# LayerNorm, linear attention and FP4 feed-forward on 8 cores: biases and x1 placed in PSUM, query tables as input, new orders

**Profile.** The page is one execution under the profiler, slowest core; times in us unless marked ns, Lnnn a source line. Parts: engine busy times, 40 slices in busy tenths (PEclk is TensorE's granted clock), DMA queues, the critical chain, the costliest instruction groups (busy, mean ns, idle before and its releaser), DMA issues.

```text
span 41.1 us, 833 instructions; the slowest of 8 cores (39.9 to 41.1 us)
## 1 busy us (share of the span) xinstructions
PE 35.7 (87%) x252; PEld 27.4 (67%) x252; DVE 29.6 (72%) x93; ACT 21.6 (52%) x62; POOL 13.5 (33%) x36
## 2 busy tenths in 40 slices
PE   1999999799999999989997259999996999999700
PEld 1246834388999989869994058674636679999500
DVE  1818962081997679999499967899999999875400
ACT  2920000494868406546589999859196484260000
POOL 3731680000001899960663037004640403000000
PEclk9999999999999999999999999999999999999998
DMA  0092898730000000000000000000000000012031
GB/s 0 30 243 77 226 247 258 221 116 3 0 0 0 0 0 0 0 0 0 8 16 0 0 0 0 0 0 8 0 0 0 16 0 0 0 57 71 0 86 42
DMA packets 2262, 1.77 MB, mean 43 GB/s; under 512 B 209, under 2 KB 2258, under 8 KB 2258
## 3 DMA queue, kind: packets, MB, share of 16 engines
q1 hardware_dynamic: 1968, 1.51, 12.8%
q10 hardware_dynamic: 290, 0.21, 2.6%
HBM read 1.46 MB, written 0.26 MB: 42 GB/s over the span
## 4 chain that ended last, share of the span: by engine, by line
PE 69%; ACT 8%; DVE 7%; issue 5%; POOL 3%; DVEq 0%; ACTq 0%
PE bank L824 8%; PE bank L1021 8%; PE bank L845 7%; PE bank L853 4%; PE bank L942 4%; PE bank L929 3%; PE bank L983 3%; PE bank L993 3%; PE bank L864 3%; ACT silu L744 3%; PE bank L880 3%; DVE x L418 3%; DVE w_t L425 3%; PE bank L936 2%; PE bank L934 2%
## 5 line engine op out<-in xcount | busy, mean ns | idle before, releaser
L929 PE MATMUL bank<-floor_row,const-bfloat16-1.0 128*128 128x384 bf16 (+1 forms) x9 | 2.8, 316 | 1.5 <-DVE w_t L425 1.2
L604 POOL COPY h_wide<-h_amax 128x352 f32<-128x352 f32 x4 | 1.9, 478 | 6.5 <-DVE h_amax L464 6.5
L824 PE MATMUL bank<-const-bfloat16-1.0 128*128 128x512 bf16 x7 | 3.1, 627 | 0.8 <-PEq L1137 0.8
L668 ACT COPY xn_t<-bank 128x256 f32<-128x256 f32 x2 | 0.7, 367 | 5.5 <-PE bank L839 5.5
L1021 PE MATMUL bank<-w_t,hq_t 128*128 128x128 f32 x24 | 3.4, 290 | 0.0
L993 PE MATMUL bank<-w_t,xq_t 128*128 128x352 f32 x8 | 3.1, 466 | 0.0
L1021 PEld LDWEIGHTS bank<-w_t,hq_t 128*128 128x128 f32 x24 | 3.0, 191 | 0.1
L845 PE MATMUL bank<-bias_rows,ones 128*128 128x512 f32 x4 | 3.0, 900 | 0.0
L335 DVE TENSOR_REDUCE w_amax<-w_ffn 128x24 f32<-128x384 f32 x3 | 1.6, 551 | 2.0 <-DMA w_ffn<-in_w_ffn 2.0
L983 PE MATMUL bank<-w_t,xq_t 128*128 128x352 f32 x8 | 3.0, 472 | 0.0
L753 ACT ACTIVATE h_scale_t<-bank 128x384 f32<-128x384 f32 x4 | 2.0, 489 | 1.4 <-PE bank L942 1.4
(11 more groups left out here) (131 smaller groups left out, 109.7 us busy)
## 6 DMA issues: line engine op xcount, KB each, us to landing
w_ffn<-in_w_ffn SPq DMA_DIRECT2D x3, 192.0 KB, 5.9
x_in<-in_x SPq DMA_DIRECT2D x2, 128.0 KB, 2.4
rope<-in_rope SPq DMA_DIRECT2D x1, 256.0 KB, 5.8
out<-y SPq DMA_DIRECT2D x4, 64.0 KB, 1.6
w_kv<-in_w_kv ACTq DMA_DIRECT2D x1, 128.0 KB, 3.5
rows<-in_rows SPq DMA_DIRECT2D x1, 128.0 KB, 5.7
pack<-in_pack ACTq DMA_DIRECT2D x1, 80.5 KB, 4.9
bias_rows<-in_bias_row ACTq DMA_DIRECT2D x1, 1.0 KB
```

The lines of the kernel that those rows point to most:

```text
L824: nc.tensor.matmul(to[:, :], nc.const_aps.tensor(1.0, [P, P], BF16), nc.const_aps.tensor(1.0, [P, 512], BF16), start=True, stop=True)
L929: nc.tensor.matmul(to[:, 0:n], nc.const_aps.tensor(1.0, [P, P], BF16), floor_row[:, 0:n], start=True, stop=False, skip_group_check=True)
```

**Timings so far.**

| | before |
|---|---|
| median of 3 runs | 42.84 us (42.72 to 43.83) |
| the profiled execution: its time / its span | 42.86 us / 41.1 us |
| TensorE products busy | 35.7 us, 87% |
| VectorE (DVE) busy | 29.6 us, 72% |
| ScalarE (ACT) busy | 21.6 us, 52% |
| GpSimd (POOL) busy | 13.5 us, 33% |
| granted TensorE clock | 1.000 on seven cores, 0.996 on the slowest |
| moved by DMA | 1.77 MB |

**Computes.**

```python
# per batch: x (512, 128); 16 heads of 8 channels; hidden size 352
a = layernorm(x)
q = gelu(a @ Wq.T + bq) + 0.21;  k = gelu(a @ Wk.T + bk) + 0.21;  v = a @ Wv.T + bv
z  = 1 / (q_head . mean_over_tokens(k_head) + 1e-6)
kv = rope(k)^T v / n;   att = (rope(q) @ kv) * z          # per head
x1 = x + layernorm(att + a) * gamma + beta
b  = layernorm(x1)
h  = silu(fp4(b) @ fp4(w_gate).T) * (fp4(b) @ fp4(w_up).T)
out = x1 + fp4(h) @ fp4(w_down).T     # fp4: blocks of 16, scale max|.|/6, to the E2M1 grid
```

**Modification.**

- ScalarE copies the key and value biases into PSUM ahead of the projections, from a bias row that a DMA spreads over all partitions (128 KB in place of 1 KB); the float32 bias products of TensorE go. Two more unread products mark those banks and the warm-up count goes from 7 to 8.
- The query tables come from memory with channels on partitions (512 KB); TensorE's eight table transposes go. The queries over their denominator stay in PSUM.
- All loads but the second half of x are issued by SyncE, w_kv, bias and pack ahead of the key table.
- The floor product of each rounding is issued apart from, and ahead of, the products that wait for the squares.
- ScalarE places x1 in PSUM ahead of the down products and copies the result out; VectorE's last additions go.
- The order of operations changes on every engine; the Silu table is loaded by ScalarE after the queries.

```diff
-WARM_UP = 7
+WARM_UP = 8
...
+        q_tables = sb("q_tables", [P, 2, TOKENS])
...
-            for j in range(PAIRS):
-                sp.dma_start(pair(x_in, j), pair(x_rows, j)).then_inc(x_loaded[j], 16)
+            sp.dma_start(pair(x_in, 0), pair(x_rows, 0)).then_inc(x_loaded[0], 16)
+            sp.dma_start(w_kv[:, :], w_kv_in).then_inc(w_kv_loaded, 16)
+            sp.dma_start(bias_rows[:, :], bias_row_in.partition_broadcast(P)).then_inc(bias_row_loaded, 16)
+            sp.dma_start(pack[:, :], pack_in).then_inc(pack_loaded, 16)
             sp.dma_start(odd_table, rope_in).then_inc(rope_loaded, 16)
             for a in range(3):
                 sp.dma_start(w_ffn[:, a], w_ffn_in[:, a]).then_inc(ffn_loaded[a], 16)
+            sp.dma_start(q_tables[:, :, :], q_tables_in).then_inc(q_tables_loaded, 16)
             sp.dma_start(rows[:, :], rows_in.partition_broadcast(P)).then_inc(rows_loaded, 16)
...
-                nc.vector.scalar_tensor_tensor(out=flat(pair(q_z, j)), in0=flat(pair(q_t, j)), scalar=QK_SHIFT,
+                nc.vector.scalar_tensor_tensor(out=z_bank[j][:, 0:PAIR * P], in0=flat(pair(q_t, j)), scalar=QK_SHIFT,
                                                in1=z_bank[j][:, 0:PAIR * P],
                                                op0=ALU.add, op1=ALU.mult).then_inc(q_z_done, 1)
-            def rotate_queries(to, table_bank, done, j):
+            def rotate_queries(to, side, done, j):
                 dve.wait_ge(q_z_done, j + 1)
-                dve.wait_ge(tables_turned, 1)
-                nc.vector.tensor_tensor(flat(pair(to, j)), flat(pair(q_z, j)), table_bank[:, PAIR * P * j:PAIR * P * (j + 1)],
+                dve.wait_ge(q_tables_loaded, 16)
+                nc.vector.tensor_tensor(flat(pair(to, j)), z_bank[j][:, 0:PAIR * P], q_tables[:, side, PAIR * P * j:PAIR * P * (j + 1)],
                                         ALU.mult).then_inc(done, 1)
...
-            def outputs(t):
-                dve.wait_ge(down_product, t + 1)
-                nc.vector.tensor_tensor(y[:, t, :], down_bank[t][:, 0:P], x1[:, t, :], ALU.add).then_inc(y_done, 1)
-            def zero_bias_rows():
-                nc.vector.memset(bias_rows[:, :], 0.0).then_inc(bias_rows_zeroed, 1)
...
-            zero_bias_rows()
             set_constants()
             in_stats(0)
...
             weight_amax(GATE)
             weight_amax(UP)
+            place_eps(0)
             rope_keys(0)
+            place_eps(1)
+            rope_keys(1)
             weight_amax(DOWN)
-            rope_keys(1)
             key_heads()
-            place_eps(0)
-            place_eps(1)
             weight_scales()
             place_eps(2)
...
             mask_heads()
             invert_denominators(1)
+            queries_over_den(0)
             widen_z(1)
-            queries_over_den(0)
             even_queries(0)
             odd_queries(0)
...
             even_queries(1)
             odd_queries(1)
+            weight_values(GATE)
             times_gamma(0)
             times_gamma(1)
             add_attention(0)
             add_attention(1)
-            weight_values(GATE)
-            x1_amax(0)
             times_gamma(2)
             times_gamma(3)
+            x1_amax(0)
             add_attention(2)
-            add_attention(3)
             x1_ratio(0)
             weight_values(UP)
+            add_attention(3)
+            weight_values(DOWN)
+            x1_values(0)
             x1_amax(1)
-            x1_values(0)
-            weight_values(DOWN)
             x1_ratio(1)
             hidden(0)
...
             hidden(3)
             hidden_amax(3)
+            hidden_values(1)
             hidden_inverse(3)
-            hidden_values(1)
             hidden_ratio(3)
-            outputs(0)
-            outputs(1)
             hidden_values(2)
             hidden_values(3)
-            outputs(2)
-            outputs(3)
...
+            set_pads()
+            make_identity()
             set_power()
-            make_identity()
-            set_pads()
+            make_centring()
+            make_head_mask()
             in_rstds(0)
             in_rstds(1)
-            make_centring()
             weight_below()
...
             def start_loads():
-                act.wait_ge(bias_rows_zeroed, 1)
-                act.dma_start(bias_rows[0:1, :], bias_row_in).then_inc(bias_row_loaded, 16)
-                act.dma_start(w_kv[:, :], w_kv_in).then_inc(w_kv_loaded, 16)
-                act.dma_start(pack[:, :], pack_in).then_inc(pack_loaded, 16)
+                act.dma_start(pair(x_in, 1), pair(x_rows, 1)).then_inc(x_loaded[1], 16)
+            def place_biases(j):
+                act.wait_ge(bias_row_loaded, 16)
+                act.wait_ge(warm, 1)
+                nc.scalar.copy(key_value_bank[j][:, :].rearrange("p (t c) -> p t c", t=PAIR),
+                               bias_rows[:, :].unsqueeze(1).to_broadcast([P, PAIR, 2 * P])).then_inc(biases_placed, 1)
+            def place_x1(t):
+                act.wait_ge(x1_done, t + 1)
+                if t < PAIRS:
+                    act.wait_ge(silu_done, t + 3)
+                else:
+                    act.wait_ge(h_done, t + 1)
+                nc.scalar.copy(down_bank[t][:, 0:P], x1[:, t, :]).then_inc(x1_placed, 1)
+            def outputs(t):
+                act.wait_ge(down_product, t + 1)
+                nc.scalar.copy(y[:, t, :], down_bank[t][:, 0:P]).then_inc(y_done, 1)
+            start_loads()
             load_gelu()
-            start_loads()
+            lifts()
+            place_biases(0)
+            place_biases(1)
             keep_xn(0)
-            lifts()
             keep_xn(1)
             negative_sines()
+            values(0)
             keys(0)
+            keys(1)
+            values(1)
             queries(0)
-            keys(1)
-            values(0)
-            values(1)
             queries(1)
+            load_silu()
             widen_weight(GATE)
             widen_weight(UP)
             widen_weight(DOWN)
+            weight_square(GATE)
             keep_kv()
-            weight_square(GATE)
             weight_square(UP)
+            weight_square(DOWN)
             weight_scale_t(GATE)
             res_variance(0)
...
             centre_x1(0)
             centre_x1(1)
-            weight_square(DOWN)
             weight_scale_t(UP)
             weight_scale_t(DOWN)
             centre_x1(2)
+            x1_square(0)
+            x1_scale_t(0)
             centre_x1(3)
             x1_variance(0)
-            x1_square(0)
-            x1_scale_t(0)
             x1_variance(1)
-            load_silu()
+            x1_variance(2)
             silu_of(0)
             x1_square(1)
             x1_scale_t(1)
-            x1_variance(2)
             silu_of(1)
             x1_variance(3)
+            hidden_square(0)
             silu_of(2)
+            silu_of(3)
+            hidden_square(1)
             hidden_scale_t(0)
-            hidden_square(0)
-            hidden_square(1)
+            place_x1(0)
             hidden_scale_t(1)
-            silu_of(3)
+            place_x1(1)
+            place_x1(2)
             hidden_square(2)
             hidden_scale_t(2)
             hidden_square(3)
             hidden_scale_t(3)
+            outputs(0)
+            outputs(1)
+            place_x1(3)
+            outputs(2)
+            outputs(3)
         @block.tensor
         def _(pe):
-            def keep_warm(n, to=warm_bank):
+            def unread_product(to):
+                return nc.tensor.matmul(to[:, :], nc.const_aps.tensor(1.0, [P, P], BF16),
+                                        nc.const_aps.tensor(1.0, [P, 512], BF16), start=True, stop=True)
+            def mark_key_value_banks():
+                unread_product(key_value_bank[0])
+                unread_product(key_value_bank[1]).then_inc(warm, 1)
+            def keep_warm(n):
                 for _ in range(n):
-                    nc.tensor.matmul(to[:, :], nc.const_aps.tensor(1.0, [P, P], BF16),
-                                     nc.const_aps.tensor(1.0, [P, 512], BF16), start=True, stop=True)
-            def turn_tables():
-                pe.wait_ge(identity_done, 1)
-                pe.wait_ge(rope_done, 1)
-                for table, to in ((even_table, even_bank), (odd_table, odd_bank)):
-                    for t in range(TILES):
-                        last = nc.tensor.transpose(to[:, t * P:(t + 1) * P], table[:, t, :], identity[:, :])
-                last.then_inc(tables_turned, 1)
+                    unread_product(warm_bank)
...
-            def bias_keys_values(j):
-                pe.wait_ge(vector_consts, 1)
-                pe.wait_ge(bias_row_loaded, 16)
-                nc.tensor.matmul(key_value_bank[j][:, :], ones[:, :],
-                                 bias_rows[:, :].unsqueeze(1).to_broadcast([P, PAIR, 2 * P]),
-                                 start=True, stop=False, skip_group_check=True)
```

(110 more changed lines are left out.)

1 line of the change is left out of this document (removed).

**Outcome.** The kernel now needs 10.2% more time.

The changed kernel took 47.25 us (median of 5 runs, 47.18 to 47.54) against 42.84 us before: the ratio is 1.102, 95% interval 1.097 to 1.108. It is slower by a tenth, where 40.3 us was forecast. In some executions of most kernels here the cores of one die run longer at a lower recorded clock: medians are over all executions and ratios leave these out, the profiled one of the changed kernel (47.18 us) is among them, and its three executions without it took 47.25 to 47.54 us.

What follows compares the result with a forecast made beforehand. TensorE's queue was taken to bound the first 8 us, VectorE the middle; 1.1 + 0.4 + 0.5 + 0.4 + 0.3 = 2.7 us took 42.84 to 40.1, less 0.2 us of gain for unforeseen waits: 40.3 us, between 39.0 and 41.7.

Steps and rivals of the forecast that it cites:

- the copy should start near 6.7 us, a gain of 1.1 us: Start: without TensorE's bias products, ScalarE's transposed copy, before at 7.76 us, starts near 6.7 us; gain 1.1 us.
- strongest way to the other side: Start: spread bias row and 512 KB table delay weights and key table, stalling ScalarE and VectorE; 43.8 us, chance slower 0.05.
- Gain of 1.1 us at the start, carried on past the weights' loads: Start to key rotation: the 1.1 us is kept although VectorE waits for feed-forward weights, now behind 127 KB more.
- 0.4 us from the order around the widening, and from the table transposes that go: Middle, VectorE: second reciprocals' widening (1.51 us) no longer ahead of first query product, table transposes gone; 0.4 us.
- 0.5 us from filling the wait for the reciprocal root: Middle, VectorE: gate weight values fill its 0.56 us wait for the reciprocal root; 0.5 us.
- 0.4 us ahead of the feed-forward: Ahead of first x1 values: down weight values fill VectorE's 0.44 us wait, earlier Silu table spares ScalarE a stall; 0.4 us.
- 0.3 us at the end: End: floor product (0.33 us) leaves the path, last rounding no longer stands behind both down products; 0.3 us.

**Why the prediction was wrong.**

**The main cause.** The change loads the key and value biases by a transfer that reads one 1 KB row for all 128 partitions, on every core, and ScalarE copies them into PSUM before it touches the transposed input. The load landed 4.0 to 7.8 us after issue (w_kv, as many bytes and just ahead of it in the queue, took 2.8 us on the slowest core), and ScalarE, in order, held the transposed input behind it until 10.60 us. With the row lying in memory 128 times, and nothing else changed, the load took 3.7 to 4.6 us and the profiled execution 43.48 us instead of 47.18 us; of the three further runs of that kernel one took 43.0 us and two took 46.0 and 48.8 us. With the biases brought in by TensorE's products again and all else as changed, the kernel took 44.89 us, and the two cores whose products ran in 1.89 us were back at the spans of the kernel before (40.6 and 40.7 us). With the 512 KB of query tables held back until the weights had landed it stayed at 46.81 us, so their bytes are not the cause. With the bias part alone put into the kernel before, that one rose from 43.14 to 48.55 us, there mostly because the spread load made the second half of x late. Taking the load out and putting it in both point to it.

About 2 us of the loss on a late core is TensorE's clock: on the slowest core it stood idle from 7.1 to 11.1 us, the granted clock fell to the lower of its two levels (1.2 GHz), and the eight projections took 3.75 us instead of 1.97 us. With 16 filling products in that hole the projections took 1.97 us at the granted clock of 1.00 and a core with rows as late 43.5 us instead of 45.5 us; the kernel took 46.29 us, so the clock alone is not the cause. The Trainium skill, TensorE: Matmul & The Clock Gate, section "What's actually happening", says that throttled is the default and activity releases it; the traces agree, with the granted clock at 0.50 behind the hole and at 1.00 with the hole filled.

**The step that failed: "the copy should start near 6.7 us, a gain of 1.1 us".** This is ScalarE's copy of the first transposed input, which the projections wait for. Its start was reckoned with a bias row that comes "behind w_kv in one queue", and nothing was put down for the load being slow of itself. The copy started at 6.75 to 10.60 us. A smaller miss in the same step: each of the two bias copies ahead of it was taken as long as a copy of 0.37 us, and the two took 1.11 us. The prediction named this mechanism as its strongest way to the other side, the spread row holding ScalarE ahead of the copy, and priced it at 43.8 us with a chance of 0.05. That wait is the one that came; the time went 3.5 us beyond the price. The load on the late cores (7.8 us) was slower than any on the page before (5.9 us), and the clock, which the prediction doesn't speak of, made the stretch behind the wait slower too: from the first key rotation to the first rotated queries the cores took 8.10 us in the median, against 7.07 us with the row full in memory.

**What was left without that load.** The kernel with the row full in memory shows what the other terms were worth. Medians over the eight cores of one execution each, us, worked out from the timelines (the last row up to the end of the last output copy); behind the first rotated queries the changed kernel itself gives the same three values (3.11, 5.40 and 12.63):

| stretch (the second contains the first; each later one starts where the one above ends) | before | row full in memory | won | predicted |
|---|---|---|---|---|
| start to first projection | 8.18 | 7.47 | 0.71 | |
| start to first key rotation | 9.71 | 10.56 | -0.85 | 1.1 |
| to first rotated queries | 7.08 | 7.07 | 0.0 | 0.4 |
| to first x1 | 3.02 | 3.12 | -0.1 | 0.5 |
| to first silu | 5.75 | 5.40 | 0.35 | 0.4 |
| to last output | 13.04 | 12.63 | 0.4 | 0.3 |

- *Gain of 1.1 us at the start, carried on past the weights' loads.* It was read from one core, whose transposed copy began at 7.76 us; over the eight cores before it was 6.24 to 7.76 us, so most had less to win. And what the shorter path won by the projection was lost at the key rotation: the gate and up weights stand behind more bytes, VectorE takes their maxima before it rotates keys, and on the slowest core of that kernel it had the second weight at 11.11 us only. With the rotation put ahead of the maxima that kernel took 44.53 us: the maxima then stood on VectorE's path (8.2 us from the first rotation to the first rotated queries instead of 7.07 us), and the clock dipped on five of eight cores.
- *0.4 us from the order around the widening, and from the table transposes that go.* It failed. In the kernel before, the head mask is made late on GpSimd, and so the first widening of the reciprocals runs clear of GpSimd's weight ratios. With the mask made early they start at once, and the first widening runs beside them. Before, and with the row full in memory (core 5 of each):

```profile
13.89 0.36 DVE L376 COPY wide_z<-z 128x128 f32<-128x128 f32 x2
...
14.46 2.43 POOL L593 TENSOR_TENSOR w_ratio<-w_ffn,w_below 128x384 f32<-128x384 f32 x3
```

```profile
13.21 2.44 POOL L585 TENSOR_TENSOR w_ratio<-w_ffn,w_below 128x384 f32<-128x384 f32 x3
13.37 1.55 DVE L380 COPY wide_z<-z 128x128 f32<-128x128 f32 x2
...
15.79 1.29 DVE L380 COPY wide_z<-z 128x128 f32<-128x128 f32 x2
```

  The same two copies took 0.36 us and 1.55 us. The second widening took 1.51 us before and 1.29 us now, and it still stands ahead of the first rotated queries (17.00 us): the new order moves only the queries over their denominator in front of it. That the collision of the first widening took the 0.4 us is read from the traces and was not tried by itself. The Trainium skill, GPSIMD Engine Reference, section "1. Specifications", says that GpSimd's SBUF interfaces are shared with VectorE, with contention for VectorE instructions in a 2-port performance mode or with two SBUF inputs. These copies have one input, and they took longer beside GpSimd's products; no run shows in which mode they ran.
- *0.5 us from filling the wait for the reciprocal root, and 0.4 us ahead of the feed-forward.* Together they gave 0.26 us of 0.9: from the first rotated queries to the first silu it took 8.77 us before and 8.51 us with the row full in memory. The gate weight values (0.55 us) moved from behind the first x1 to ahead of it, so the first of the two stretches grew by 0.1 us and the second shrank by 0.35 us; that the second comes near its 0.4 us is luck. The wait for the root is gone, but VectorE stood 0.38 us ahead of the first x1 even so, behind its own products with gamma.
- *0.3 us at the end.* The stretch that holds it, from the first silu on, won 0.4 us, and the floor of the last rounding ran ahead of the down products, as expected. How much of the 0.4 us is the floor isn't shown.

So the rest of the change is worth about 0.65 us behind the key rotation, by the medians of one execution each, and loses 0.85 us ahead of it. The kernel before held 42.8 to 43.6 us in those runs, the one with full rows 43.0 us at best.

**What to carry to other kernels.**

Before a product on TensorE is replaced by a copy of another engine, price the load that feeds the copy as a load of its own kind, and put no in-order engine's first critical work behind it: here a row of 1 KB, spread, took up to 7.8 us. A product that looks like waste at the start may also be what keeps TensorE's clock up until the inputs come (no run here tried that by itself), so the gap that its removal opens has to be looked at on every core. An operation moved forward on one engine sets free the next one there; ask what that one then runs beside. And judge two terms of a sum together where an operation moves from one stretch into the other.

**What the runs showed of the hardware.**

- Reading one 1 KB row for 128 partitions, with all eight cores doing it: 4.0 to 7.8 us to landing in the changed kernel, different from core to core (3.3 to 7.7 us in two further kernels with the same load in the same place); the same 128 KB from 128 separate rows took 3.7 to 4.6 us. On the slowest core 31 to 86 GB/s were moved in the 3.4 us from 3.4 us on, and 166 to 321 GB/s behind. It slowed other loads as well: where it was issued ahead of the second half of x, VectorE began on that at 6.4 to 9.0 us instead of 3.9 to 4.7 us. Whether it is the one row or the eight cores reading together isn't shown: no run did it on fewer cores.
- TensorE's clock fell behind a short hole too. In the changed kernel core 5 got its bias rows early, waited 1.4 us for VectorE ahead of 11.48 us, and then ran at a granted clock of 0.50 from 13 to 22 us; it was among the slowest (44.7 us).

```profile
9.00:12.00 3.00, 1.57 (x10) 1.12 (x8) 1.84 (x7) 2.91 (x7) 0.00 (x0) 1.00 0.86 254
...
14.00:20.00 6.00, 6.00 (x30) 6.00 (x30) 3.57 (x10) 1.30 (x3) 3.90 (x5) 0.50 0.01 3
```

- The granted clock in the records doesn't show all of it. On core 0 of the changed kernel it reads 1.00 throughout, yet the eight projections took 3.62 us, nearly the 3.75 us of core 2 at 0.50. In the kernel with the bias products put back the same four products took 3.62 us on core 0 and 1.89 us on core 1, both at a recorded 1.00. The length of equal products on different cores is the better witness.
